# The first tile of the attention layers started among the last chunk's products of the stage before

## The diff under test

The last chunk's pieces named in HELD leave the lists of the first part and are called by name between the pieces of tile 0, or, for `n3b` on POOL and `n3c` on the others, in rounds 1 to 3 of the loop. The clear of `big1` goes to ACT in two halves and that of `big0` to POOL, which clears half of its columns. The tables' scaling, the loads of tables, scales and output weights, and the weight copies stand earlier. The tables' two buffers change places, since the first now overlays space that the first part still uses.

```diff
-    "SP": ... n3c 0 0 608.484, wt 0 0 648.963, wt 0 1 680.437, wt 0 3 681.605, wt 0 2 704.729, n3c 1 0 732.129
+    "SP": ... n3c 0 0 608.484, n3c 1 0 732.129, wt 0 0 360, wt 0 1 361, wt 0 2 475, wt 0 3 476, qs 0 0 540
-    "DVE": ... wt 0 0 594.023, wt 0 1 636.255, wt 0 2 644.256, wt 0 3 670.363, wt 0 4 713.704, wt 0 5 877.085
+    "DVE": ... wt 0 0 340, wt 0 1 341, wt 0 2 470, wt 0 3 471, wt 0 4 580, wt 0 5 581, lo 0 0 550
-    "ACT": ... wt 0 0 556.208, wt 0 1 589.078, wt 0 2 680.111, wt 0 3 709.607, wt 0 4 724.268, wt 0 5 869.366
+    "ACT": ... wt 0 0 300, wt 0 1 301, wt 0 2 430, wt 0 3 431, wt 0 4 540, wt 0 5 541
+ONCE = ("wt", "qs", "lo")
+HELD = {"SP": ("n3c",), "PE": ("pm", "fo", "n3a", "n3b", "n3c"), "DVE": ("fo", "n3c"), "ACT": ("n3a", "n3b"), "POOL": ("wv", "n3b")}
+HELD_FROM = {("PE", "pm"): 5, ("POOL", "wv"): 4}
...
+                if c == NC - 1 and what in HELD[engine] and int(j) >= HELD_FROM.get((engine, what), 0):
+                    continue
 # SP
+            eng.dma_start(tab[:, 1, :, :], tab_d[0]).then_inc(s["d_tab0"], 16)
+            eng.dma_start(wo[:, 0, :, :], wo_d[0]).then_inc(s["d_wo"], 16)
...
+                elif what == "qs":
+                    q.wait_ge("p_fp", 4 * NC)
+                    eng.dma_start(qsb[:, 0, :, :], qs_d[0]).then_inc(s["d_qs"], 16)
...
-            q.wait_ge("v_x3", NC)
-            eng.dma_start(qsb[:, 0, :, :], qs_d[0]).then_inc(s["d_qs"], 16)
-            eng.dma_start(tab[:, 0, :, :], tab_d[0]).then_inc(s["d_tab0"], 16)
-            eng.dma_start(wo[:, 0, :, :], wo_d[0]).then_inc(s["d_wo"], 16)
+            q.wait_ge("p_pm", 8 * NC)
...
-                    q.wait_ge("g_zero", 2)
+                    q.wait_ge("a_zero", 2)
 # PE
-            for n in range(NG + 2):
+            first("pm", NC - 1, 5)
+            proj(0, 0)
+            first("pm", NC - 1, 6)
+            proj(0, 1)
+            first("pm", NC - 1, 7)
+            first("fo", NC - 1, 0)
+            proj(0, 4)
+            first("n3a", NC - 1, 0)
+            proj(0, 2)
+            first("n3b", NC - 1, 0)
+            proj(0, 3)
+            proj(0, 5)
+            turn_q(0, 0)
+            turn_q(0, 1)
+            proj(1, 0)
+            proj(1, 1)
+            for n in range(1, NG + 2):
                 q4, u = n % 4, n // 4
+                if n == 2:
+                    first("n3c", NC - 1, 0)
 # DVE
-            low(0)
-            for n in range(NG + 2):
+            rotate(0, 0)
+            first("fo", NC - 1, 0)
+            rotate(0, 1)
+            reduced(0, 0)
+            reduced(0, 1)
+            for n in range(1, NG + 2):
                 q4, u = n % 4, n // 4
+                if n == 3:
+                    first("n3c", NC - 1, 0)
 # ACT
+            def cleared_v(h):
+                ac.wait_ge("v_half", 4)
+                ac.wait_ge("p_sd", NC)
+                ac.wait_ge("d_ys", 64 * GR)
+                eng.activation(big1[:, 4096 * h:4096 * h + 4096], zero[:, 0:1].to_broadcast([P, 4096]), ACT.Copy, scale=1.0, bias=0.0).then_inc(s["a_zero"], 1)
+
             high(0)
+            cleared_v(0)
+            cleared_v(1)
+            square(0, 0)
+            square(0, 1)
+            first("n3a", NC - 1, 0)
+            v_out(0, 0)
+            first("n3b", NC - 1, 0)
             high(1)
-            for n in range(NG + 2):
+            for n in range(1, NG + 2):
 # POOL
-            po.wait_ge("v_x3", NC)
-            eng.memset(big0[:, :], 0.0).then_inc(s["g_zero"], 1)
-            eng.memset(big1[:, :], 0.0).then_inc(s["g_zero"], 1)
...
+            def cleared_k():
+                po.wait_ge("v_rc", NC)
+                po.wait_ge("g_z", 8 * NC)
+                eng.memset(big0[:, :].rearrange("p (r s n) -> p r s n", r=8, s=2)[:, :, 1, :], 0.0).then_inc(s["g_zero"], 1)
...
+            first("wv", NC - 1, 4)
             tables(0)
-            for n in range(NG + 2):
+            for r in range(5, 8):
+                first("wv", NC - 1, r)
+            add(0, 0)
+            cleared_k()
+            add(0, 1)
+            for n in range(1, NG + 2):
                 q4, u = n % 4, n // 4
+                if n == 2:
+                    first("n3b", NC - 1, 0)
```

More of the change, by code:

```diff
@@ L78 @@
     "SP": """px 0 0 -125.753, px 1 0 -2.913, lx 0 0 241.918, sy 0 0 254.420, sy 0 1 309.246, sy 0 2 312.565, sy 0 3 375.786,
-        n3c 0 0 608.484, wt 0 0 648.963, wt 0 1 680.437, wt 0 3 681.605, wt 0 2 704.729, n3c 1 0 732.129""",
+        n3c 0 0 608.484, n3c 1 0 732.129, wt 0 0 360.000000, wt 0 1 361.000000, wt 0 2 475.000000, wt 0 3 476.000000,
+        qs 0 0 540.0""",
     "PE": """px 0 0 -31.490, px 1 0 29.819, n1a 0 0 53.589, n1b 0 0 76.188, n1c 0 0 132.039, ra 0 0 142.623, n1a 1 0 169.155,
@@ L94 @@
         n3a 1 0 636.299, n3b 1 0 637.571, n3c 1 0 679.322""",
[L95 to L132, removed]
@@ new lines @@
+    "DVE": """step 0 0 -13.825, step 0 1 -12.069, step 0 2 -10.313, step 0 3 -8.557, step 0 4 -6.801, step 0 5 -5.045,
+        step 0 6 -3.289, step 0 7 -1.533, step 0 8 0.223, step 0 9 1.980, step 0 10 3.736, step 0 11 5.492, step 0 12 7.248,
+        step 0 13 9.004, step 0 14 10.760, step 0 15 12.516, step 0 16 14.272, step 0 17 16.028, step 0 18 17.785,
+        step 0 19 19.541, step 0 20 21.297, step 0 21 23.053, step 0 22 24.809, step 0 23 26.565, step 0 24 28.321,
+        step 0 25 30.077, step 0 26 31.833, step 0 27 33.589, step 0 28 35.346, step 0 29 37.102, step 0 30 38.858,
+        step 0 31 40.614, step 1 0 50.298, u 0 0 51.137, step 1 1 53.296, step 1 2 56.294, step 1 3 59.292, step 1 4 62.290,
+        step 1 5 65.288, step 1 6 68.286, step 1 7 71.284, step 1 8 74.282, step 1 9 77.280, step 1 10 80.278,
+        step 1 11 83.276, step 1 12 86.274, step 1 13 89.272, step 1 14 92.270, step 1 15 95.268, step 1 16 98.266,
+        step 1 17 101.264, step 1 18 104.262, step 1 19 107.260, step 1 20 110.258, step 1 21 113.256, step 1 22 116.254,
+        step 1 23 119.252, step 1 24 122.250, step 1 25 125.248, step 1 26 128.246, step 1 27 131.244, step 1 28 134.242,
+        n1c 0 0 135.968, step 1 29 137.240, step 1 30 140.238, step 1 31 143.236, ra 0 0 155.575, u 1 0 185.079,
+        xt 0 0 190.934, n1c 1 0 205.644, ra 1 0 209.198, xt 1 0 213.996, rk 0 0 216.680, he 0 0 253.708, he 0 1 261.296,
+        he 0 2 283.718, he 0 3 291.424, he 0 4 315.281, he 0 5 319.246, he 0 6 339.659, he 0 7 341.703, sh 0 0 374.778,
+        sh 0 1 388.245, xr 0 0 397.972, sh 1 0 404.756, n2c 0 0 409.944, fs 0 0 428.037, sh 1 1 431.975, fb 0 0 434.096,
+        fb 0 1 437.218, wv 0 0 439.059, wv 0 1 449.692, xr 1 0 457.036, wv 0 2 459.849, wv 0 3 463.232, wv 0 4 468.595,
+        wv 0 5 481.424, n2c 1 0 486.738, wv 0 6 496.596, wv 0 7 502.301, fs 1 0 507.549, fo 0 0 511.407, fb 1 0 517.979,
+        fb 1 1 521.947, wv 1 0 524.326, wv 1 1 527.002, wv 1 2 530.344, wv 1 3 532.224, wv 1 4 539.445, wv 1 5 542.776,
+        wv 1 6 557.245, wv 1 7 570.535, n3c 0 0 571.121, fo 1 0 619.092, n3c 1 0 683.368, wt 0 0 340.000000,
+        wt 0 1 341.000000, wt 0 2 470.000000, wt 0 3 471.000000, wt 0 4 580.000000, wt 0 5 581.000000, lo 0 0 550.0""",
@@ new lines @@
+    "ACT": """px 0 0 -15.132, step 0 0 -14.386, step 0 1 -12.585, step 0 2 -10.784, step 0 3 -8.983, step 0 4 -7.182,
+        step 0 5 -5.381, step 0 6 -3.580, step 0 7 -1.779, step 0 8 0.022, step 0 9 1.823, step 0 10 3.623, step 0 11 5.424,
+        step 0 12 7.225, step 0 13 9.026, step 0 14 10.827, step 0 15 12.628, step 0 16 14.429, step 0 17 16.230,
+        step 0 18 18.031, step 0 19 19.832, step 0 20 21.633, step 0 21 23.434, step 0 22 25.235, px 1 0 26.007,
+        step 0 23 27.036, step 0 24 28.837, step 0 25 30.638, step 0 26 32.439, step 0 27 34.240, step 0 28 36.041,
+        step 0 29 37.842, step 0 30 39.643, step 0 31 41.444, step 1 0 49.449, step 1 1 52.616, step 1 2 55.782,
+        n1a 0 0 56.510, step 1 3 58.949, step 1 4 62.116, step 1 5 65.282, step 1 6 68.449, step 1 7 71.615, step 1 8 74.782,
+        n1b 0 0 74.965, step 1 9 77.948, step 1 10 81.115, step 1 11 84.281, step 1 12 87.448, step 1 13 90.614,
+        step 1 14 93.781, step 1 15 96.947, step 1 16 100.114, step 1 17 103.280, step 1 18 106.447, step 1 19 109.613,
+        step 1 20 112.780, step 1 21 115.947, step 1 22 119.113, step 1 23 122.280, step 1 24 125.446, step 1 25 128.613,
+        step 1 26 131.779, step 1 27 134.946, step 1 28 138.112, step 1 29 141.279, step 1 30 144.445, step 1 31 147.612,
+        ra 0 0 164.143, n1a 1 0 187.906, n1b 1 0 194.504, ra 1 0 208.633, tx 0 0 238.694, he 0 0 250.249, he 0 1 255.442,
+        ey 0 0 257.320, ey 0 1 266.101, tx 0 1 270.869, he 0 2 283.461, he 0 3 287.242, ey 0 2 288.052, tx 0 2 296.873,
+        ey 0 3 301.565, he 0 4 310.122, he 0 5 316.011, ey 0 4 321.943, tx 0 3 324.987, ey 0 5 339.830, he 0 6 340.848,
+        he 0 7 341.740, ey 0 6 360.548, ey 0 7 365.487, sh 0 0 367.940, sh 0 1 386.170, n2a 0 0 400.320, sh 1 0 402.493,
```

(80 more changed lines are left out.)

## What the kernel has to compute

```python
# first part, for all positions
px, g = x @ Ws.T + bs, sigmoid(x @ Wg.T + bg)
state = tanh(px[t] + state); out[t] = g[t] * state      # over 256 steps
x1 = layernorm(x + out)
x2 = layernorm(x1 + shared_swiglu(x1) + routed_swiglu(x1))   # 1 of 8 experts
k, q = unitnorm(x2 @ Wk.T + bk), unitnorm(x2 @ Wq.T + bq)
A = einsum('sbnq,sbnv->bnvq', k, v * w)                  # s: the 16 sequences; 16 heads of 8
x3 = layernorm(x2 + (einsum('sbnq,bnvq->sbnv', q, A) * r) @ Wo.T + bo)
# second part, 6 layers, 16 heads of 64, windows of 32 positions
q, k, v = shift_tokens(x) @ Wqkv[l]
q, k = l2norm(q) * qs, l2norm(k) * ks                    # then rotary tables
x = x + softmax(mask(8 * q @ k_two_windows.T)) @ v_two_windows @ Wo[l]
x = x + (a * gelu(gate)) @ W2[l] + b2[l]                 # from layernorm(shift_tokens(x)) @ W1[l] + b1[l]
return layernorm(x3 + x)
```

## Baseline

| | |
|---|---|
| median of 3 runs | 3596.34 us (3588.68 to 3597.26) |
| the profiled execution | 3587.5 us |
| its span | 3585.7 us |
| PE busy | 3356.6 us, 94% |
| PE weight loads busy | 2680.1 us, 75% |
| POOL busy | 2825.6 us, 79% |
| DVE busy | 2802.9 us, 78% |
| ACT busy | 2542.3 us, 71% |
| the chain that ended last | PE 82%, POOL 6%, issue 4%, DVE 3%, ACT 2% |

### Its profile

The page is one execution under the profiler, slowest core; times in us unless marked ns, Lnnn a source line. Parts: engine busy times, 40 slices in busy tenths (PEclk is TensorE's granted clock), DMA queues, the critical chain, the costliest instruction groups (busy, mean ns, idle before and its releaser), DMA issues.

```text
span 3585.7 us, 148597 instructions
## 1 busy us (share of the span) xinstructions
PE 3356.6 (94%) x64228; PEld 2680.1 (75%) x64228; DVE 2802.9 (78%) x4876; ACT 2542.3 (71%) x4686; POOL 2825.6 (79%) x3470
## 2 busy tenths in 40 slices
PE   3798996899999999999999999999999999999997
PEld 2565553778888888888888888887887887888875
DVE  3376665788888888888888888888888888888873
ACT  3333223678888788888887888887888887887863
POOL 1355645889898888898898888888888888888871
PEclk8798998999999999999999999999999999999998
DMA  3332211211121111122111121112111112111110
GB/s 99 97 104 78 86 54 47 54 42 43 44 54 45 47 43 43 43 53 51 39 43 47 49 54 39 43 44 51 46 47 42 41 45 50 42 43 48 38 43 24
DMA packets 126732, 183.45 MB, mean 51 GB/s; under 512 B 29824, under 2 KB 61440, under 8 KB 126080
## 3 DMA queue, kind: packets, MB, share of 16 engines
q1 hardware_dynamic: 119232, 146.15, 16.3%
q0 software_dynamic: 6848, 27.80, 2.6%
HBM read 59.01 MB, written 14.16 MB: 20 GB/s over the span
## 4 chain that ended last, share of the span: by engine, by line
PE 82%; POOL 6%; issue 4%; DVE 3%; ACT 2%; DMA 1%; another core or an unknown queue 0%; POOLq 0%; ACTq 0%; DVEq 0%
PE bank L548 21%; PE bank L611 10%; PE bank L622 9%; PE bank L584 7%; PE bank L558 5%; PE bank L568 4%; PE bank L595 4%; PE bank L685 4%; PE bank L663 3%; PE bank L674 3%; PE bank L463 1%; PE bank L523 1%; PE bank L631 1%; PE bank L502 1%; PE bank L528 1%
## 5 line engine op out<-in xcount | busy, mean ns | idle before, releaser
L548 PE MATMUL bank<-wqkv,xs 128*128 128x512 f32 x3456 | 1045.6, 420 | 21.6 <-DVE m L1059 13.7
L1806 POOL TENSOR_TENSOR m<-m 128x512 f32<-128x512 f32 x576 | 754.6, 1319 | 27.9 <-DVE m L1059 27.7
L548 PEld LDWEIGHTS bank<-wqkv,xs 128*128 128x128 f32 x3456 | 591.8, 191 | 114.4 <-issue 16.7
L1070 DVE TENSOR_REDUCE ss<-sq 128x8 f32<-128x512 f32 x768 | 506.4, 671 | 98.2 <-ACT sq L1418 97.9
L1059 DVE TENSOR_TENSOR m<-bank,tab 128x512 f32<-128x512 f32 x768 | 522.7, 681 | 2.4 <-POOL m L1806 2.4
L1418 ACT ACTIVATE sq<-bank 128x512 f32<-128x512 f32 x768 | 454.7, 599 | 70.1 <-PE bank L548 51.8
L1814 POOL TENSOR_TENSOR S<-S,nw 128x1024 f32<-128x1024 f32 x192 | 367.0, 1911 | 106.7 <-DVE S L1090 102.1
L611 PEld LDWEIGHTS bank<-P,big 64*64 64x64 f32 x24576 | 379.6, 135 | 95.5 <-issue 94.3
L1057 DVE TENSOR_TENSOR m<-bank,tab 128x512 f32<-128x512 f32 x576 | 392.5, 681 | 44.9 <-PE bank L568 19.2
L1822 POOL TENSOR_TENSOR S<-S,rs 128x512 f32<-128x512 f32 x384 | 396.9, 1050 | 30.4 <-DVE rs L1104 29.8
L611 PE MATMUL bank<-P,big 64*64 64x32 f32 x24576 | 402.8, 220 | 7.8 <-issue 7.6
(11 more groups left out here) (229 smaller groups left out, 6572.2 us busy)
## 6 DMA issues: line engine op xcount, KB each, us to landing
big<-vst SPq DMA_DIRECT2D x1536, 64.0 KB, 2.0
stage<-in_wqkv SPq DMA_DIRECT2D x36, 256.0 KB, 3.1
tab<-in_tab SPq DMA_DIRECT2D x48, 128.0 KB, 2.2
xsort<-big SPq DMA_DIRECT2D x4, 960.0 KB, 8.4
big<-xsort SPq DMA_DIRECT2D x12, 256.0 KB, 7.4
ysort<-big SPq DMA_DIRECT2D x12, 256.0 KB
wo<-in_wo SPq DMA_DIRECT2D x6, 512.0 KB, 3.6
big<-in_x SPq DMA_DIRECT2D x8, 256.0 KB, 3.5
```

The costliest lines, as they stand in the source:

```text
L548: m = eng.matmul(pb[:, :], xt[a], wqkv[:, z, 512 * part:512 * part + 512], start=(n == 0), stop=(n == 2))
L1070: eng.tensor_reduce(ss[:, g // 2 % 2, a:a + 8], sq[:, part % 2, :].rearrange("p (h d) -> p h d", d=DH), axis=X_AX, op=ALU.add).then_inc(s[ ...
L1806: eng.tensor_tensor(turned(g, part), turned(g, part), m2[:, part % 2, :], ALU.add).then_inc(s["g_add"], 1)
```

## A guess before measuring

The prediction took latency, not any engine's amount of work, to bound the kernel where the change acts. The first rotation's 30.6 us less 2, 3.5 and 2 given back leaves 23 us: 3573 us, range 3561 to 3587.

## On the chip

About level: a run takes 0.46% less time than it did.

The changed kernel took 3575.02 us, the median of 5 runs (3574.2 to 3583.16), against 3593.26 us (3588.68 to 3597.26) of the kernel before in the same comparison. The ratio is 0.9954, with a 95% interval of 0.9942 to 0.9967. The medians are 18.2 us apart; the ratio alone gives 16.5 us. The profiled execution took 3574.2 us, its span is 3572.4 us.

The account below looks back on a forecast made before the run.

Parts of the forecast that it names:

- The border was bound by latency: Between the last chunk and the first tile, latency and not the amount of any engine's work bounds the kernel.
- DVE is free at 570.0, the first rotation at 573: After the last chunk's products, three more microseconds for projection and squares put the first rotation at 573, 30.6 us earlier.
- The weight copies may cost as much as 2 us: Weight copies placed inside the chunks may cost as much as the 2 us that a smaller clock dip may add.
- the other side: Early weight copies or queued first tile hold in-order engines in the chunks' chain: 3608 us; slower by over 0.3%, chance 0.04.
- What is given back: Behind the border's gain: about 2 us between the rotations, 3.5 for POOL's half clear, 2 charged for the normalization.
- The sum: At the border, 30.6 us earlier rotation less 2, 3.5 and 2 us given back leaves 23 us.
- All later tiles shift by it: Behind the border, all later tiles shift by the 23 us, since they repeat at PE's pace.
- A smaller dip of the clock may add 2 us: At the border, where PE waits and the granted clock is 0.63, a smaller dip may add 2 us of gain.

## Looking back

### Why the time came near the forecast, and which steps of the prediction did not hold

**The main cause.** The first rotation is DVE's product of the first tile's projection with the rotary table. Before the change it had to wait for the last chunk's normalization, two clears of 6.92 us on POOL and the tables' scaling, and started at 603.69; in the changed kernel it starts at 582.55 in DVE's timeline, 21.1 us earlier. About 16 us of this lead are still there at every later mark that was read, up to 847 us. The time fell from 3593.26 to 3575.02 us. I had forecast 3573 us, from 23 us of gain.

**How much of this was luck.** The gain is 18.2 us by the medians and 16.5 us by the ratio, 5 to 6.5 us less than forecast. The time came within 2 us of the forecast in part because I had subtracted the gain from 3596.34 us, the median of 3 runs, while the kernel before has 3593.26 us over 5. And within the gain, 9.5 us too many at the first rotation were partly balanced by 2.2 us too many given back behind it.

At the start of the root chain (POOL's small steps on the squared norms of a pair of tiles), where both kernels go over into the same order of work, the lead is 18.0 us. The traces of the kernel before, of the changed kernel, and of the changed kernel without the overlap (the last chunk's products and normalization put ahead of the first tile again) give its parts; the residual sum is the last chunk's sum ahead of its normalization:

| part | us at the root chain |
|---|---|
| the chunks' end is later (residual sum at 585.90 instead of 577.79, without the overlap) | -8.1 |
| shorter clears, early tables, early copies: from residual sum to root chain 30.2 instead of 45.4 us, without the overlap | +15.2 |
| the overlap: 605.24 with it, 616.12 without | +10.9 |

These are single executions. The one without the overlap was 1.3 us later than the changed kernel already at DVE's last product (579.31 against 578.00), so the overlap itself is nearer to 9.6 us and the later end nearer to 6.8.

**The border was bound by latency: right.** POOL's clears and the normalization stood in the chain while DVE idled 11.66 us just before its first rotation and PE up to 8.8 us in one piece. With ACT's clear alone given back to POOL the root chain came 5.1 us later and the kernel took 3580.53 us. Without the overlap the kernel took 3581.33 us and began the root chain at 616.12, still 7.1 us ahead of the kernel before. So neither the overlap nor the shorter clears are the whole; the overlap is about half of the lead in the traces. The prediction did not split these two, and my expectation for the run without the overlap, which gave the overlap some 15 us of the gain, was too high.

**"DVE is free at 570.0, the first rotation at 573": wrong, the step that failed.** It has three faults. First, 570.0 was the end of the last product that the chain shows, not of the last that DVE does: in DVE's timeline of before another product starts at 571.21 and its sum ends at 573.0. Second, the chunks end later: that last product is at 578.00 in the changed kernel. Third, two weight copies (2.27 us) and the `Xr` of the chunk before the last (0.68 us) stand between DVE's last sum and its first rotation. The rotation came at 582.6, 9.6 us later than forecast.

**"The weight copies may cost as much as 2 us": too small, and a main part of the chunks' lateness.** Before the change DVE's six copies of the first layer's weights stood behind its last product, where DVE waited for the normalization anyway; at their new places they stand in DVE's busy stretches. With the new places alone, on the kernel before, the residual sum came at 585.37 instead of 577.79 and the kernel took 3596.31 us, 0.12% more (0.02 to 0.22). But 2.95 us of that lateness stand in the trace before the first moved copy or load had run: in that execution the granted clock was 0.67 from 420 to 430 us, and in the kernel before 0.98. So the copies explain at most 4.6 of the 7.6 us there. With the copies moved to idle moments of the changed kernel the first rotation came at 577.00 instead of 582.55 and the root chain at 601.08 instead of 605.24, though the time of 3575.28 us does not show it beyond its spread. This was the mechanism that I had named for the other side, in a smaller form: engines that run in order, held by a copy. It cost 4.2 us at the root chain and did not eat the gain.

**What is given back, 7.5 us (2 for work between the first rotations, 3.5 for POOL's half clear, 2 for the normalization): a little high in the sum, and laid on the wrong piece.** From the first rotation to the root chain the kernel before takes 19.5 us (603.69 to 623.22) and the changed one 22.7 (582.55 to 605.24): 3.2 us. Between the first and second pair's root chains the changed kernel needs 27.9 us, and the kernels with the normalization ahead of tile 0 need 25.8: 2.1 us more. In all 5.3 us instead of 7.5. The half clear took 3.51 us as forecast, from 586.45, but it does not stand in the chain: POOL still idled 2.32 us ahead of its sums at 594.22. What stands in the chain is the normalization, for which I had charged only 2 us. ACT waits 4.85 us for the last chunk's centred product with the next tile's squares queued behind it, DVE, which needs them, idles 4.09 us until 592.86, and POOL's small steps of the normalization hold its sums from 596.86 to 600.1.

**The sum.** 21.1 us at the first rotation instead of 30.6, less 5.3 instead of 7.5, is 15.9 us by the second pair (649.01 to 633.14) instead of 23. In the whole time the ratio gives 16.5 us and the medians 18.2.

**"All later tiles shift by it": right as far as the traces were followed.** The lead is 15.9 us at the second pair's root chain, 16.1 at the fifth (737.37 to 721.32) and 16.7 at 847 us.

**"A smaller dip of the clock may add 2 us": the dip is smaller, its worth is open.** The lowest 20 us stretches at the border have a granted clock of 0.52 and 0.63 before and 0.74 after the change. Behind the second pair the lead grows by only 0.8 us; what the clock gives ahead of that pair is not separated from the rest.

**What stays open.** How much of the whole time belongs to the overlap: the traces have 7.5 to 9.6 us at the border, and the ratios with and without it (0.9954 and 0.9968) differ by 5 us with intervals that overlap. Whether the early lateness is chance: at 424 us every kernel with changed places is 1.9 to 3.9 us behind the kernel before, with a granted clock of 0.65 to 0.83 instead of 0.98, but each has one trace only, and in the kernel with new places for the copies alone nothing that was moved had run by then. Of the copies' part in the changed kernel the pair at 481 explains 2.3 us by its own time; the rest comes in steps of 1 us or less further on, and no run isolates the steps one by one.

### What to carry to other kernels

Work that is moved out of a border must land where the engine really idles: read the timeline of that engine at that place, since the mean busy share (DVE 78% here) and the chain hide both where it is free and where it isn't. When one engine's last work before a border is wanted, take it from the engine's timeline and not from the chain, which shows only the pieces that were waited for. To size such a change, compare marks that both kernels share behind the border; the whole time scatters by more than most of the terms. Compare a mark ahead of the first changed instruction as well: here one execution was 2.95 us late before anything that had been moved ran.

### What the hardware showed that I had not expected

A weight copy on DVE (128 x 512, two operands in SBUF) takes far longer beside a POOL product. In the changed kernel the pair at 538.10, beside tiny POOL steps only, took 1.28 us, and the pair at 481.04 took 2.38 us. DVE's rows, then POOL's, in the timeline of the changed kernel:

```profile
481.04 2.38 DVE L1068 TENSOR_TENSOR wqkv<-stage,wqkv 128x512 fp32r<-128x512 f32 x2
...
538.10 1.28 DVE L1068 TENSOR_TENSOR wqkv<-stage,wqkv 128x512 fp32r<-128x512 f32 x2
```

```profile
481.56 1.32 POOL L1807 TENSOR_TENSOR gg<-big,Ar 128x512 f32<-128x512 f32 x1 [0.36 <-PE bank L543]
...
538.22 0.62 POOL L1761 TENSOR_TENSOR lr<-lr 128x4 f32<-128x4 f32 x1
538.92 0.52 POOL L1763 TENSOR_TENSOR lr<-lr,lv 128x4 f32<-128x4 f32 x1
```

A POOL product of 1.32 us runs inside the slow pair, and the pair is 1.1 us longer. The other way round, POOL's tiny steps at 538.22 and 538.92 take 0.62 and 0.52 us beside the copies, and 0.20 us elsewhere. The page "SBUF — State Buffer" of the Trainium skill, in the section "SBUF: two separate sides", states that VectorE and GpSimd take a shared port pair in turns, each for a whole instruction, when the VectorE operation has two inputs in SBUF and the GpSimd operation reads SBUF. The trace agrees, with these 1.1 us on DVE and 0.3 to 0.4 us on POOL. In this case a pair of copies that takes 1.3 us beside small steps took up to 2.4 us beside a product of POOL.

ACT's clear was about as fast as POOL's: 3.56 us for 128 x 4096 (7.12 for two), against POOL's 3.51 us for the same size.
